# Query/key projections two batches ahead, and stacks before stores on the sync queue, in a gated cross-attention and mixture-of-experts layer

**Trace summary.** The page is one execution under the profiler, slowest core; times in us unless marked ns, Lnnn a source line. Parts: engine busy times, 40 slices in busy tenths (PEclk is TensorE's granted clock), DMA queues, the critical chain, the costliest instruction groups (busy, mean ns, idle before and its releaser), DMA issues.

```text
span 526.2 us, 14265 instructions
## 1 busy us (share of the span) xinstructions
PE 446.4 (85%) x5528; PEld 283.6 (54%) x5528; DVE 416.6 (79%) x920; ACT 279.1 (53%) x474; POOL 267.4 (51%) x230
## 2 busy tenths in 40 slices
PE   2547678998979898998989898998979898996697
PEld 2335665565635664466645565565646564564343
DVE  3949788978867898978986998979897998776645
ACT  4423935396516954396526943396427752593240
POOL 3010611487145943578146934577148924484164
PEclk9988779999979999899989998999999998996889
DMA  5682007120542007120442009020532027000001
GB/s 162 197 195 75 12 4 180 41 94 15 134 104 82 10 12 194 43 92 10 117 122 82 10 12 218 20 90 12 144 93 82 10 63 175 14 12 21 1 10 42
DMA packets 38137, 39.58 MB, mean 75 GB/s; under 512 B 4408, under 2 KB 34016, under 8 KB 38112
## 3 DMA queue, kind: packets, MB, share of 16 engines
q1 hardware_dynamic: 37264, 39.24, 27.6%
q10 hardware_dynamic: 848, 0.00, 0.1%
HBM read 11.69 MB, written 4.19 MB: 30 GB/s over the span
## 4 chain that ended last, share of the span: by engine, by line
PE 45%; DVE 16%; POOL 12%; DMA 9%; ACT 7%; SPq 6%; issue 4%; POOLq 0%; DVEq 0%; ACTq 0%
PE ps L476 24%; DMA q_op<-qs 8%; POOL pr L1230 8%; PE ps L494 6%; PE ps L533 5%; PE ps L379 3%; SPq L295 3%; PE ps L517 3%; POOL e_in L1213 3%; DVE st L904 2%; DVE res L1058 2%; SPq L280 2%; DVE mx L926 2%; DVE pr L860 2%; DVE ks L856 1%
## 5 line engine op out<-in xcount | busy, mean ns | idle before, releaser
L476 PE MATMUL ps<-eT,y2T 128*128 128x512 f16 x768 | 194.6, 395 | 0.8 <-DVE ls L938 0.8
L476 PEld LDWEIGHTS ps<-eT,y2T 128*128 128x128 f16 x768 | 69.8, 101 | 77.1 <-issue 12.6
L715 ACT ACTIVATE e_in<-ps,gs 128x256 f32<-128x256 f32 x184 | 74.9, 465 | 54.5 <-PE ps L476 54.2
L926 DVE TENSOR_REDUCE mx<-ps 128x4 f32<-128x512 f32 x128 | 80.4, 679 | 12.9 <-PE ps L494 12.2
L1230 POOL TENSOR_TENSOR pr<-pf,pr 128x1024 f16<-128x1024 f32 x32 | 69.5, 2171 | 39.1 <-ACT pf L750 39.1
L533 PE MATMUL ps<-vv,pr 128*128 128x34 f16 x1536 | 49.9, 180 | 24.6 <-POOL pr L1230 20.8
L747 ACT ACTIVATE pr<-ps 128x1024 f16<-128x1024 f32 x64 | 64.6, 1010 | 5.1 <-PE ps L517 5.1
L533 PEld LDWEIGHTS ps<-vv,pr 128*128 128x128 f16 x1536 | 45.3, 97 | 40.0 <-POOL pr L1230 31.5
L750 ACT ACTIVATE pf<-ps 128x1024 f32<-128x1024 f32 x64 | 64.8, 1012 | 2.1 <-POOL pr L1230 1.2
L494 PE MATMUL ps<-k_op,q_op 128*64 128x128 f16 x1024 | 45.6, 237 | 21.4 <-DMA q_op<-qs 20.9
L860 DVE TENSOR_TENSOR pr<-pf,pr 128x1024 f16<-128x1024 f32 x32 | 50.8, 1589 | 11.4 <-ACT pf L750 11.2
(11 more groups left out here) (127 smaller groups left out, 685.9 us busy)
## 6 DMA issues: line engine op xcount, KB each, us to landing
k_op<-ks SPq DMA_DIRECT2D x48, 256.0 KB
q_op<-qs SPq DMA_DIRECT2D x24, 256.0 KB
c_in<-in_ctx SPq DMA_DIRECT2D x8, 512.0 KB, 4.8
x_in<-in_x SPq DMA_DIRECT2D x8, 512.0 KB, 3.8
out<-acc SPq DMA_DIRECT2D x32, 128.0 KB, 1.7
vv<-vv SPq DMA_DIRECT2D x8, 272.0 KB, 3.3
e_in<-in_L_ffn_expert_w SPq DMA_DIRECT2D x1, 2048.0 KB, 14.3
vv<-vv SPq DMA_DIRECT2D x8, 204.0 KB, 3.4
```

Of the source, the lines that this page charges most:

```text
L476: mm = pe.matmul(ps[:, bank, :], y2T[:, a, k, t * P:(t + 1) * P], eT[:, w, k, e * 512:(e + 1) * 512], start=m == 0, stop=m == 5)
L715: a = act.activation(tmp[:, t % 3 % 2, e, q * D:(q + 1) * D], ps[:, expert_bank(j, t, e), q * D:(q + 1) * D], ACT.Copy, scale=gs[:, t, 2 * ...
L926: dve.tensor_reduce(mx[:, c, 4 * hq:4 * hq + 4], ps[:, FIRST_BANKS[g % 4], :].rearrange("p (h k) -> p h k", h=4), AX.X, ALU.max).then_inc( ...
```

**Timings so far.**

| what | value |
|---|---|
| median of 3 runs (lowest to highest) | 523.21 us (522.91 to 527.96) |
| profiled execution, its own time | 527.95 us, span 526.2 us |
| granted TensorE clock, mean | 0.945 |
| busy: PE, DVE, ACT, POOL | 446.4 (85%), 416.6 (79%), 279.1 (53%), 267.4 (51%) us |
| from one first pass to the next, middle batches | 58.5 us; of it PE busy 53.35, DVE busy 49.88 |
| chain that ended last | PE 45%, DVE 16%, POOL 12%, DMA 9%, ACT 7%, sync queue 6% |
| PE ps L494 waiting for DMA q_op<-qs | 20.9 us, 7 times, longest 6.1 |
| PE ps L533 waiting for POOL pr L1230 | 20.8 us, 23 times |
| loads c_in and x_in, 512 KB each, to landing | 4.8 and 3.8 us |
| DMA from 0 to 38 us | 0.70 busy, 191 GB/s |

**Task.**

```python
def xattn(query, key, value, Wq, bq, Wk, bk, Wv, bv, Wo, bo):
    q, k, v = (proj(t, W, b) for ...)                 # t @ W.T + b, split into 16 heads
    scores = einsum('bhqd,bhkd->bhqk', q, k) / sqrt(16)
    keep = (abs(i - j) <= 64) & (j <= i)
    attn = softmax(where(keep, scores, -inf))
    return (attn @ v) @ Wo.T + bo

def ffn(x, gate_w, gate_b, expert_w, expert_b):
    gates = softmax(x @ gate_w.T + gate_b)
    top_gates, top_idx = top_k(gates, 2)
    expert_out = einsum('bsh,eoh->bseo', x, expert_w) + expert_b
    return (take(expert_out, top_idx) * top_gates).sum(axis=2)

x = x + tanh(g_xattn[0]) * xattn(layernorm(x), ctx_1024, ctx_1024, ...)
x = x + tanh(g_ffn[0]) * ffn(layernorm(x), ...)
```

**Patch.** K and Q of batch i+2 are now made in the tail of batch i, and those of batch 1 before batch 0. V stays one batch ahead; both halves move from around the gate logits to around the transposes of `att`. `x` is loaded a second time, straight into `res`. The stacks of batch i+1 go out behind the second maxima of batch i, and the stores of batch i-1 behind them. The PSUM banks of the two projections trade places, and batch 6 gets a copy of the body of its own.

```diff
@@ sync queue
-            def load_next(i):
-                sp.wait_ge(s_res, i + 1)
-                sp.dma_start(x_in[:], tok(x, i + 1)).then_inc(n_x, 16)
-                sp.wait_ge(s_ct, KC * (i + 1))
-                sp.dma_start(c_in[:], tok(ctx_in, i + 1)).then_inc(n_ctx, 16)
+            def load_ctx(i):
+                sp.wait_ge(s_ct, KC * i)
+                sp.dma_start(c_in[:], tok(ctx_in, i)).then_inc(n_ctx, 16)
+            def load_x(i):
+                sp.wait_ge(s_y1, TP * i)
+                sp.dma_start(x_in[:], tok(x, i)).then_inc(n_x, 16)
+            def load_residual(i):
+                after(sp, s_ac, 2 * i)
+                sp.dma_start(res[:], tok(x, i)).then_inc(n_res, 16)
...
-            def batch(i, experts, more):
+            def batch(i, experts, more, ahead):
+                if ahead:
+                    load_ctx(i + 2)
+                    load_x(i + 2)
+                load_residual(i)
                 max_rows(i, 0)
-                if more:
-                    load_next(i)
                 max_rows(i, 1)
-                if experts:
-                    store(i - 1, 0)
-                    store(i - 1, 1)
                 if more:
                     stack_k(i + 1)
                     stack_q(i + 1)
-                if experts:
-                    store(i - 1, 2)
-                if more:
                     shift_v(i + 1)
                 if experts:
-                    store(i - 1, 3)
+                    for t in range(TP):
+                        store(i - 1, t)
+            load_ctx(1)
+            load_x(1)
             stack_k(0)
             stack_q(0)
@@ tensor: first_pass, then the tail of batch
-                if g in (2, 3):
-                    pe.wait_ge(s_vl, 2 * i + g - 1)
+                if g in (0, 1):
+                    if more:
+                        pe.wait_ge(s_ql, KC * (i + 1) + g + 1)
+                    else:
+                        pe.wait_ge(s_vl, 2 * i + g + 1)
+                if g in (2, 3) and more:
+                    pe.wait_ge(s_kl, KC * (i + 1) + g - 1)
...
                 if more:
-                    for k in range(KC):
-                        ctx_transposes(i + 1, k)
+                    project_v(i + 1, 0)
                 pe.wait_ge(s_a, 2 * TP * (i + 1))
                 for k in range(KC):
                     transpose(2 + k, att, k, s_at)
                 if more:
+                    project_v(i + 1, 1)
                     expert(3, 2)
-                    for k in range(KC):
-                        y1_transposes(i + 1, k)
                 else:
                     expert(3, 0)
+                if ahead:
+                    for k in range(KC):
+                        ctx_transposes(i + 2, k)
                 output_projection(i)
...
-                if more:
-                    project_k(i + 1)
-                    project_q(i + 1)
+                if ahead:
+                    for k in range(KC):
+                        y1_transposes(i + 2, k)
+                    project_k(i + 2)
+                    project_q(i + 2)
                 expert(3, 3)
...
                 for k in range(KC):
                     transpose(2 + k, y2, k, s_yt)
-                if more:
-                    project_v(i + 1, 0)
                 gate_logits(i, with_experts)
                 if more:
-                    project_v(i + 1, 1)
                     for g in range(3):
-                        first_pass(i + 1, g)
+                        first_pass(i + 1, g, ahead)
...
-            batch(0, False, True)
+            for k in range(KC):
+                ctx_transposes(1, k)
+            for k in range(KC):
+                y1_transposes(1, k)
+            project_k(1)
+            project_q(1)
+            batch(0, False, True, True)
@@ vector: the tail of batch
                 if more:
-                    first_norm(i + 1)
+                    v_low(i + 1, 0)
+                if ahead:
+                    first_norm(i + 2)
...
                 if more:
-                    ctx_low(i + 1)
-                    y1_low(i + 1)
+                    v_low(i + 1, 1)
+                if ahead:
+                    ctx_low(i + 2)
...
                 second_aggregate(i)
-                if more:
-                    k_low(i + 1)
+                if ahead:
+                    y1_low(i + 2)
                 second_norm(i)
-                if more:
-                    q_low(i + 1)
+                if ahead:
+                    k_low(i + 2)
+                    q_low(i + 2)
...
-                if more:
-                    v_low(i + 1, 0)
                 gates(i, more)
...
+            norm_statistics(1)
+            first_norm(1)
+            ctx_low(1)
+            y1_low(1)
+            k_low(1)
+            q_low(1)
@@ gpsimd
-                pool.wait_ge(s_y1, TP * (i + 1))
-                pool.tensor_tensor(res[:, :, :], x_in[:, :, :], bot[...], ALU.add).then_inc(s_res, 1)
+                pool.wait_ge(n_res, 16 * (i + 1))
+                pool.tensor_tensor(res[:, :, :], res[:, :, :], bot[...], ALU.add).then_inc(s_res, 1)
```

More of the change, by code:

```diff
@@ L145, in flamingo_layer @@
         s_bz, s_bw, s_bh, s_bl, s_bp = sem("bv_zeros"), sem("bv_wide"), sem("bv_hi"), sem("bv_lo"), sem("bv_product")
-        n_x, n_ctx = sem("loaded_x"), sem("loaded_ctx")
+        n_x, n_ctx, n_res = sem("loaded_x"), sem("loaded_ctx"), sem("loaded_residual")
         s_mv1, s_y1, s_res = sem("stats1"), sem("y1_done"), sem("res_done")
@@ L342, in _ @@
                 sp.dma_start(eb3[r * E:(r + 1) * E, :], ebp[:, part, :]).then_inc(n_eb3, 16)
-            batch(0, False, True)
-            with sp.Fori(1, B - 1) as i:
-                batch(i, True, True)
-            batch(B - 1, True, False)
+            batch(0, False, True, True)
+            with sp.Fori(1, B - 2) as i:
+                batch(i, True, True, True)
+            batch(B - 2, True, True, False)
+            batch(B - 1, True, False, False)
             for t in range(TP):
@@ L383, in y1_transposes @@
                 pe.wait_ge(s_y1, TP * (i + 1))
-                transpose(6 + k, y1, k, s_xt)
+                after(pe, s_vl, 2 * i)
+                transpose(4 + k, y1, k, s_xt)
             def ctx_transposes(i, k):
                 pe.wait_ge(n_ctx, 16 * (i + 1))
-                transpose(4 + k, c_in, k, s_ct)
+                if isinstance(i, int) and i == 1:
+                    pe.wait_ge(s_kl, KC)
+                transpose(6 + k, c_in, k, s_ct)
             def project(bank, w, src, j, done):
@@ L402, in project_k @@
                 for j in range(KC):
-                    project(4, WK, cT, j, s_k)
+                    project(6, WK, cT, j, s_k)
             def project_q(i):
@@ L407, in project_q @@
                 for j in range(KC):
-                    project(6, WQ, y1T, j, s_q)
+                    project(4, WQ, y1T, j, s_q)
             def by_token(bank, src, w, done, tiles=range(TP)):
@@ L423, in project_v @@
             def project_v(i, half):
-                if half == 0:
-                    pe.wait_ge(s_ql, KC * (i + 1))
-                by_token(6, cT, WV, s_v, range(2 * half, 2 * half + 2))
+                if isinstance(i, int) and i == 0:
+                    pe.wait_ge(s_ql, KC)
+                by_token(4, cT, WV, s_v, range(2 * half, 2 * half + 2))
             def gates_transposed(j):
@@ L479, in expert_product, with first_pass @@
                 mm.then_inc(s_mo, 1)
-            def first_pass(i, g):
+            def first_pass(i, g, more=True):
                 c, hq = divmod(g, 4)
@@ L555, in gate_logits, with batch @@
                 mm.then_inc(s_lg, 1)
-            def batch(i, with_experts, more):
+            def batch(i, with_experts, more, ahead):
                 def expert(t, e):
@@ L565, in batch @@
                 expert(0, 0)
-                first_pass(i, 3)
+                first_pass(i, 3, more)
                 expert(0, 1)
@@ L660, in _ @@
             mm.then_inc(s_bp, 1)
-            batch(0, False, True)
+            for k in range(KC):
[4 more added lines that the diff above has]
+            project_q(1)
+            batch(0, False, True, True)
             pe.wait_ge(s_pc, POOL_CONSTS)
             pe.wait_ge(n_eb3, 48)
-            with pe.Fori(1, B - 1) as i:
-                batch(i, True, True)
-            batch(B - 1, True, False)
+            with pe.Fori(1, B - 2) as i:
+                batch(i, True, True, True)
+            batch(B - 2, True, True, False)
+            batch(B - 1, True, False, False)
             for n in range(TP * NEB):
@@ L700, in y1_high @@
                 for k in range(KC):
-                    high(y1T[:, 0, k, :], ps[:, 6 + k, :], s_xt, KC * i + k + 1, s_xh)
+                    high(y1T[:, 0, k, :], ps[:, 4 + k, :], s_xt, KC * i + k + 1, s_xh)
             def ctx_high(i):
                 for k in range(KC):
-                    high(cT[:, 0, k, :], ps[:, 4 + k, :], s_ct, KC * i + k + 1, s_ch)
```

(69 more changed lines are left out.)

**After the run.** New time over old: 1.0423, so slower.

With the change the kernel takes 544.95 us, median of 4 runs (544.38 to 549.5); the kernel before took 523.06 (521.15 to 527.96). The ratio is 1.0423, 95% interval 1.0332 to 1.0513: slower by 21.9 us.

What follows compares the result with a forecast made beforehand. The prediction took the kernel as bound by TensorE and VectorE in turn, with a stop at each seam. It summed 523.2 + 5.5 + 2 - 2 + 0.5 = about 529 us, range 516 to 536.

Steps and rivals of the forecast that it cites:

- the wait for the stacks would go, and the gates come next: At the seam: PE's 2.22 us idle for the stacks should go, sent half a batch earlier; behind the logits, gates follow.
- the stretch from the gate logits to the second maxima transposes would still shorten by 2.7 us: Behind the logits: shortens by about 2.7 us, not 3.8 plus V; VectorE's row maxima, about 10.5 us, set the pace.
- The gates take 7.06 us, not 6: Behind the logits: gates take about 6 of 7.6 us without `v_low` (0.7) and the first scores' wait (0.9).
- the slow matmuls were booked as a cost of the wait for the stacks: At the seam: 2.22 us idle and slow matmuls behind it were put at 3.8 us lost a batch, six times.
- the tail would grow by 2.4 to 3.2 us as V leaves its holes: Tail of a batch: V's halves, 1.48 us each, become plain PE work; it grows by 2.4 to 3.2 us.
- the wait for y2T: In the first hole, behind the y2 transposes: without V, PE waits 1.57 us, as the last batch shows.
- a loop batch would change by -0.3 to +0.5 us: Each loop batch: shorter gate stretch against longer tail changes it by -0.3 to +0.5 us.
- the start would cost 5.5 us and batch 0 another 2: Start up to the first pass: loads and batch 1's projections cost 5 to 6 us, and 2 more in batch 0.
- The two loads were to hold up the stacks: At the start: two 512 KB loads, about 5.5 us, go ahead of stacks for which PE already waits 6.08 us.
- 6 us of projections, which the prediction named without a price: At the start: batch 1's projections precede the first pass; no size of their own was given.
- batch 6, without the work for a batch two ahead, would give 2 us back: Batch 6, near the end: it loses that work and gives 2 us back.

**Why the prediction had the direction and missed the size.**

The main cause of the 21.9 us is twofold, and in the traces the larger part, 11.3 of 16.4 us, is at the start: the loads, norm and projections of batch 1 came in front of batch 0. The start took 8.15 us more and batch 0 3.15; with batch 1's work there left out the changed kernel took 534.53 us instead of 544.95 (9.5 us less, when each is set against the kernel before measured beside it). In the loop the wait that was removed was worth 0.2 us a batch (57.38 with it, 57.20 without, one batch of each at the full clock), because the gate chain ran beside it and ended only 1.15 us ahead of TensorE. V, moved out of its holes, lengthened the tails of batches 1 to 5 by 2.6 to 2.9 us. And TensorE's slow matmuls came back, in three of four middle batches behind the gates, where they cost 1.5 us. Together batches 1 to 5 took 7.8 us more; batches 6 and 7 and the end gave 2.7 back.

Three stretches of one middle batch, from the times at which TensorE starts each, show the loop. "Slow" says where six expert matmuls took 2.4 to 2.8 us instead of 1.47:

| us | slow | logits to second maxima transposes | to last values | tail, to next logits | batch |
|---|---|---|---|---|---|
| before | ahead of the gates | 20.02 | 21.55 | 16.89 | 58.46 |
| before, another batch | none | 18.98 | 21.52 | 16.88 | 57.38 |
| before, stacks left out | behind the gates | 20.22 | 21.58 | 16.88 | 58.68 |
| the same, another batch | none | 18.82 | 21.51 | 16.87 | 57.20 |
| with the change | behind the gates | 19.64 | 21.56 | 19.52 | 60.72 |
| the same, another batch | ahead of the gates | 18.24 | 21.50 | 19.53 | 59.27 |
| change, V back around the logits | behind the gates | 21.17 | 21.57 | 17.94 | 60.68 |
| the same, another batch | none | 18.37 | 21.49 | 17.94 | 57.80 |
| the same, fillers in the gate wait | none | 18.36 | 21.50 | 17.95 | 57.81 |

Point by point:

- **That the wait for the stacks would go, and the gates come next: right.** TensorE waits for the gates 12.8 us in all, where it waited 0.4. The kernel before, with its stacks left out, shows the swap by itself: 2.14 us for the gates in place of 2.22 for the stacks, and a kernel that is no faster (527.52 us beside 522.16).
- **That the stretch from the gate logits to the second maxima transposes would still shorten by 2.7 us: the step that failed.** It shortened by 0.3 to 0.4 in two batches (20.02 to 19.64 in the table) and by 1.8 in one (a fourth, slow before at 22.51, took 19.75). Two terms were wrong. The gates take 7.06 us, not 6: the step that forms them took 1.30 us with GpSimd's adds beside it, and 0.25 with these held back and in the kernel before. And the slow matmuls were booked as a cost of the wait for the stacks, to vanish with it. They came back. Ahead of the gates they fill a wait and cost nothing with the change: 59.27 us, and 59.25 in batches with none, in a changed kernel with filler matmuls in its waits. Behind the gates VectorE's maxima set the pace; there VectorE waits 1.07 us for the first of them to come back through ScalarE, which stands behind the slow experts, where it does not wait with the slow matmuls ahead, and the batch takes 60.72 us, 1.5 more. In the kernel before they were not free either, though ahead of the gates: 58.46 us with them and 57.38 without.
- **That the tail would grow by 2.4 to 3.2 us as V leaves its holes: right.** It grew by 2.63 (16.89 to 19.52), with the wait for y2T at 1.65 us (forecast 1.57). Putting V back shortened the tail by 1.6 and, with no slow matmuls behind the gates, left the stretch of the gates as it was: 57.80 us a batch for 59.27, so V's place is worth 1.5 us. Where slow matmuls followed the gates, that gain was lost again (60.68).
- **That a loop batch would change by -0.3 to +0.5 us: wrong, by the failed step.** Three middle batches took 59.27, 60.72 and 60.82 us for 58.45.
- **That the start would cost 5.5 us and batch 0 another 2: too small, and by another way.** The start grew by 8.15 us in the trace, batch 0 by 3.15. The first pass of two traces of kernels with the old start began at 38.62 and 37.27 us, so the 8.15 is good to a microsecond or so. The two loads were to hold up the stacks. Instead TensorE waits 5.65 us for y1 of batch 1, and then 6 us of projections, which the prediction named without a price, stand ahead of the first pass. VectorE came to the x of batch 1 at 33.97 us; set to it early it still waited for the load until 32.2, and the first pass was no earlier (2.1 us earlier in a kernel with V back as well).
- **That batch 6, without the work for a batch two ahead, would give 2 us back: not as reasoned.** Batch 6 gave 0.29, since TensorE waits 4.75 us for y2 where the projections were. Batch 7 gave 1.97 and the end 0.40, so the sum of 2.7 is near by luck.

What stays open: 5.5 of the 21.9 us stand in no trace, since the profiled run of the kernel before was its longest. No run shows what decides in which batch the slow matmuls fall behind the gates. With V back and fillers in the gate wait the kernel took 535.51 us, which is 8.5 less against the kernel before measured beside it; that and the 9.5 of the start would make 18 of the 21.9, an estimate, if they add; no kernel had both.

The Trainium skill, in "TensorE: Matmul & The Clock Gate", section "What's actually happening", says that the array gets either half or all of its clock's pulses, by how busy it was. The traces agree: six matmuls take 2.74 us or 1.47, and with V back the granted clock from the logits to the second maxima transposes was 0.84 in a batch with the slow matmuls and 1.00 in the same batch with fillers.

**What to carry to other kernels.**

Before a wait is taken away, look for the chain that runs beside it and ask when that one ends; here the next one ended about 1 us earlier, and the removed wait of 2.2 us was worth 0.2. Work moved out of a hole must be priced as plain work and the hole as idle again. Slow matmuls behind a wait are not simply that wait's cost: ask where the clock will be low once the idle time has moved, and whether TensorE has time to spare there. Compare batches with the same clock before a gain or a loss is put down to an edit: here batches of one kernel, with the same code, differed by up to 2.9 us (57.80 and 60.68).

**What the hardware showed that was not expected.**

A small VectorE step on two operands in SBUF, of 0.25 us, takes 1.30 us beside a GpSimd add of 1.26 that starts as it does. VectorE and GpSimd timelines of the kernel after:

```profile
343.79 1.30 DVE L977 SCALAR_TENSOR_TENSOR gt<-gsel,tg,erec 128x32 f32<-128x32 f32 x1
```
```profile
343.78 1.26 POOL L1246 TENSOR_TENSOR e_in<-e_in 128x512 f32<-128x512 f32 x1
```

The add ends at 345.04 us, the step at 345.09: the step lasts as long as the add. With the adds held until the gates were done it took 0.25. The Trainium skill, in "SBUF — State Buffer", section "Who interferes with whom", says that a VectorE instruction with two SBUF inputs contends with a GpSimd instruction that reads SBUF; this trace agrees.
